# Respacing a copy, and moving preparation between the stages, in a two-layer graph kernel

### What is the reference?

```python
edge_index = jnp.stack([src, dst])
h = jnp.maximum(_layernorm(x), 0.0)
x = x + _L0_gnn_ref(h, src, dst, edge_attr_20, edge_weight, edge_attr_3, ...)
h = jnp.maximum(_layernorm(x), 0.0)
x = x + _L1_gnn_ref(h, edge_index, Wq, bq, Wkv, bkv, Wo, bo)
...
# layer 0: messages W(f_ij) * (s_j, v_j) per edge, segment_sum over idx_i, two small products
agg = jax.ops.segment_sum(x_ij, idx_i, num_segments=n)
...
# layer 1: attention over the edges of each target
q = (s @ Wq.T + bq).reshape(M, H, Dh)
kv = (s @ Wkv.T + bkv).reshape(M, H, 2 * Dh)
a = jnp.einsum('ehc,ehc->eh', q[tgt], k[src]) * scale
ex = jnp.exp(a - jax.ops.segment_max(a, tgt, num_segments=M)[tgt])
o = jax.ops.segment_sum(ex / denom[tgt] * v[src], tgt, num_segments=M)
return o @ Wo.T + bo
```

### What does the change do?

- The copy goes in 17, 10 and 13 chunks instead of 12, 16 and 12. In `step_a` a chunk comes in every second step, in `step_b` in every 1.4th; loads run two chunks ahead instead of three.
- The high and low halves of the weights, and the sorted rows of dst, are made behind the last edge tile and in the first steps of `step_b`, the halves of Wq in its steps 6 and 7.
- The links (which neighbours in the sorted dst row are equal) are made in five pieces instead of at once.
- In the attention the updated rows of the first two tiles are gathered ahead of the wait for K and V, and the first tile is normalised in `step_b`; 16 rows of the source output are stored ahead of the attention, instead of 9.

```diff
@@ -30,10 +30,10 @@
 CH = 1024
 FLAT = N * D // P
 NCH = -(-FLAT // CH)
-FIRST = 12
-IN_A = 16
+FIRST = 17
+IN_A = 10
 AHEAD = 4
-SRC_EARLY = 9
+SRC_EARLY = 16
 SRC_STEPS = 6
 SENT_AT_ONCE = 2
 YR = 7
@@ -41,7 +41,7 @@
 XR = 4
 REST = NCH - FIRST - IN_A
 BR = 4
-LEAD = 3
+LEAD = 2
 EPS = 1e-5
 Y0 = 1.0 / math.sqrt(4.0 * math.pi)
 Y1 = math.sqrt(3.0 / (4.0 * math.pi))
@@ -70,6 +70,22 @@
 def chunk_buffer(c):
 
     return c % BR if c < FIRST + IN_A else c % 2
+
+
+def chunk_of_step(first, apart, n, tau):
+
+    ks = [k for k in range(n) if first + int(apart * k) == tau]
+    return ks[0] if ks else None
+
+
+def chunk_of_a(tau):
+
+    return chunk_of_step(1, 2, IN_A, tau)
+
+
+def chunk_of_b(tau):
+
+    return chunk_of_step(2, 1.4, REST, tau)
 
 
 def chunk_use(c):
@@ -420,10 +436,11 @@
                 base_store(c, g_base, c + 1)
 
             def step_a(tau, b):
-                if 2 <= tau < IN_A + 2 - LEAD:
-                    base_load(FIRST + LEAD + tau - 2)
-                if 2 <= tau < IN_A + 2:
-                    base_store(FIRST + tau - 2, v_base, tau - 1)
+                k = chunk_of_a(tau - 1)
+                if k is not None:
+                    if k + LEAD < IN_A:
+                        base_load(FIRST + LEAD + k)
+                    base_store(FIRST + k, v_base, k + 1)
                 if isinstance(tau, int) and tau in (2, 4, 6):
 
                     eng.wait_ge(by_src.v_rank, NT // Q + 1)
@@ -447,10 +464,12 @@
                 if real(tau):
                     wait(eng, bp_st, tau - 1)
                     eng.dma_start(Pt[b][:, :], psort[bass.ds(G * tau, P), :]).then_inc(b_P[b], 16)
-                if 0 <= tau - 1 < REST:
-                    base_load(FIRST + IN_A + tau - 1)
-                if 0 <= tau - 2 < REST:
-                    base_store(FIRST + IN_A + tau - 2, g_base, FIRST + tau - 1)
+                k = chunk_of_b(tau + 1)
+                if k is not None:
+                    base_load(FIRST + IN_A + k)
+                k = chunk_of_b(tau)
+                if k is not None:
+                    base_store(FIRST + IN_A + k, g_base, FIRST + k + 1)
                 if tau == 6:
 
                     eng.wait_ge(d_wl1, 48)
@@ -563,8 +582,9 @@
                 if real(tau + AHEAD):
                     wait(eng, bv_x1, tau - 1)
                     rows_to_slot(tau + AHEAD)
-                if 0 <= tau - 2 < REST:
-                    add_bias(eng, FIRST + IN_A + tau - 2, g_base)
+                k = chunk_of_b(tau)
+                if k is not None:
+                    add_bias(eng, FIRST + IN_A + k, g_base)
                 for t in spread(tau, NT // 2):
                     scatter(table, srow_i[:, t:t + 1], slot_i[:, t:t + 1], N, g_table)
                 if tau == NT // 2:
@@ -576,6 +596,18 @@
 
             for r in range(2):
                 gather(xd[r], x, dx_i[:, r:r + 1], N, c_x[r])
+
+            def x1_rows(t):
+
+                wait(eng, c_x[t % 2], dma_count(t, t % 2))
+                wait(eng, c_xd[t % 2], dma_count(t - 2, t % 2))
+                gather(xd[t % XR], x1c, td[:, t:t + 1], EP, c_xd[t % 2])
+
+            def x_rows(t):
+
+                wait(eng, cs_hd, t - 3)
+                wait(eng, cg_y, t - 3)
+                gather(xd[t % XR], x, dx_i[:, t:t + 1], N, c_x[t % 2])
             for c in range(NCH - 2, NCH):
                 eng.wait_ge(base_out[chunk_buffer(c)], 16 * chunk_use(c))
             eng.wait_ge(v_scale, 8)
@@ -586,13 +618,16 @@
             eng.wait_ge(g_look, 2 * 16 * NT)
             for q in range(2):
                 eng.wait_ge(b_x1c[q], 8 * NT)
+            for t in range(2):
+                x1_rows(t)
 
             def step_c(tau, b):
+                if real(tau + 1) and tau > 0:
+                    x1_rows(tau + 1)
                 if real(tau):
                     t = tau
-                    wait(eng, c_x[b], dma_count(t, b))
-                    gather(xd[t % XR], x1c, td[:, t:t + 1], EP, c_xd[b])
                     if t == 0:
+                        x_rows(2)
                         for q in range(2):
                             eng.wait_ge(b_k[q], 8 * NT)
                             eng.wait_ge(b_v[q], 8 * NT)
@@ -604,11 +639,8 @@
                     wait(eng, cv_y, t - 3)
                     wait(eng, c_xd[1 - b], dma_count(t, 1 - b))
                     eng.tensor_tensor(xb[t % XR], xd[t % XR], bo_sb[:, :], ALU.add).then_inc(cg_y, 1)
-                if real(tau + 2):
-                    t = tau + 2
-                    wait(eng, cs_hd, tau - 1)
-                    wait(eng, cg_y, tau - 1)
-                    gather(xd[t % XR], x, dx_i[:, t:t + 1], N, c_x[b])
+                if real(tau + 3):
+                    x_rows(tau + 3)
                 if 1 <= tau <= SRC_STEPS:
                     for t in range(*src_rows_of(tau)):
                         src_row(t)
@@ -686,8 +718,6 @@
                                    accum_out=norm2[:, i:i + 1]).then_inc(s_norm, 1)
                 if 15 <= tau < 20:
                     key_group(sk_f, tau - 15, 2)
-                if 21 <= tau:
-                    key_group(dk_f, tau - 21, 8)
                 if tau == 13:
                     eng.wait_ge(p_norm, 1)
                     eng.activation(norm[:, :], banks[7][:, 0:3], ACT.Sqrt).then_inc(s_norm, 1)
@@ -713,9 +743,11 @@
                     wait(eng, a_scat[q], dma_count(t - 2, q))
                     eng.activation(Pt[q][:, 0:C], banks[4][:, 3 * C:4 * C], ACT.Copy,
                                    scale=rcut[:, bass.ds(t, 1)]).then_inc(as_S, 1)
-                if 19 <= tau < 22:
-                    weight_high(tau - 19, (wq_sb, wk_sb, wv_sb)[tau - 19])
             over_tiles(eng, 3, step_a, PEEL_A)
+            weight_high(1, wk_sb)
+            for g in range(2):
+                key_group(dk_f, g, 8)
+            weight_high(2, wv_sb)
             for g in range(2, NT // Q):
                 key_group(dk_f, g, 8)
             for c in range(FIRST + IN_A - BR, FIRST + IN_A):
@@ -752,6 +784,8 @@
                     wait(eng, bp_Ts, t - 1)
                     eng.activation(hs[q], XO[:, t, :], ACT.Relu, bias=nb[q][:, 1:2],
                                    scale=rstd[q][:, 1:2]).then_inc(bs_hs, 1)
+                if tau == 6:
+                    weight_high(0, wq_sb)
             over_tiles(eng, 2, step_b)
 
             def step_c(tau, b):
@@ -953,10 +987,8 @@
                     eng.wait_ge(d_dk, 16)
                     eng.wait_ge(s_keys, 6)
                     columns(dst_tiles[:, 0:P, 0], dst_tiles[:, 1:P + 1, 0], dst_tiles[:, 0:P, 1])
-                if 20 <= tau:
-                    row_group(dst_tiles[:, :, 0], tau - 20, 6, 6, 6)
             over_tiles(eng, 3, step_a, PEEL_A)
-            for g in range(3, NT // Q):
+            for g in range(NT // Q):
                 row_group(dst_tiles[:, :, 0], g, 6, 6, 6)
 
             def project(bank, h_parts, w, ks):
@@ -990,8 +1022,8 @@
                 if real(tau - 2):
                     t = tau - 2
                     if t == 0:
-                        eng.wait_ge(s_w, 3)
-                        eng.wait_ge(v_scale, 8)
+                        eng.wait_ge(s_w, 2)
+                        eng.wait_ge(v_scale, 7)
                     wait(eng, bs_hTs, t + 1)
                     wait(eng, bv_hTs, t + 1)
                     wait(eng, bv_k, t)
@@ -1008,6 +1040,8 @@
                     project(banks[6], hTs[b], 2, range(4)).then_inc(bp_v, 1)
             over_tiles(eng, 2, step_b)
             eng.wait_ge(d_wl1, 64)
+            eng.wait_ge(s_w, 3)
+            eng.wait_ge(v_scale, 8)
 
             def step_c(tau, b):
                 q = 1 - b
@@ -1213,9 +1247,9 @@
                 eng.tensor_scalar(descale[:, :], pow2[:, :].bitcast(f32), 1.0 / (W_TOP * H_SCALE), None, ALU.mult)
                 eng.tensor_scalar(w_scale[:, :], inv2[:, :].bitcast(f32), W_TOP, None, ALU.mult).then_inc(v_scale, 1)
 
-            def weight_low(i, w):
-
-                eng.wait_ge(s_w, i + 1)
+            def weight_low(n, i, w):
+
+                eng.wait_ge(s_w, n)
                 eng.wait_ge(v_scale, 5)
                 eng.scalar_tensor_tensor(w_parts[i][:, 1], w, w_scale[:, i:i + 1], w_parts[i][:, 0],
                                          ALU.mult, ALU.subtract).then_inc(v_scale, 1)
@@ -1265,18 +1299,15 @@
                     stt(M[b][:, 1, :], banks[2][:, 3 * C:4 * C], SC_B, w[1], ALU.mult, ALU.mult)
                     stt(M[b][:, 3:6, :], banks[2][:, 0:3 * C].rearrange("p (i c) -> p i c", i=3), SC_D,
                         w[3].unsqueeze(1).broadcast_to([P, 3, C]), ALU.mult, ALU.mult).then_inc(av_M, 1)
-                if 1 <= tau <= IN_A:
-                    add_bias(eng, FIRST + tau - 1, v_base)
+                k = chunk_of_a(tau)
+                if k is not None:
+                    add_bias(eng, FIRST + k, v_base)
                 if tau == 2:
                     eng.memset(ones, 1.0).then_inc(v_scale, 1)
```

(69 more changed lines are left out.)

### What did one profiled run look like?

How to read it: one execution, slowest core, us unless ns; L and a number is a source line. 1 busy time by engine, 2 the same in 40 slices (tenths; PEclk the granted TensorE clock), 3 DMA queues, 4 the chain that set the end, 5 groups by cost and what they waited for, 6 DMA issues and landing times.

```text
span 635.5 us, 8120 instructions
## 1 busy us (share of the span) xinstructions
PE 486.9 (77%) x2265; PEld 276.9 (44%) x2265; DVE 455.6 (72%) x1239; ACT 234.6 (37%) x500; POOL 353.8 (56%) x320
## 2 busy tenths in 40 slices
PE   6779485546388756887888998636799999999971
PEld 2656254435266643443444444312345444454430
DVE  8647877647568936676776666736899999999850
ACT  0635443445235733333334434212343333433210
POOL 2654677756443255654787677038667656564210
PEclk9989778777689958999999999876899999999997
DMA  5866778987776155899966437235345433442000
GB/s 127 288 180 188 232 232 329 289 195 157 189 210 240 51 171 209 250 259 297 293 228 215 151 125 273 89 115 158 128 160 161 128 119 109 132 135 90 28 30 10
DMA packets 43946, 110.75 MB, mean 174 GB/s; under 512 B 10808, under 2 KB 11764, under 8 KB 43370
## 3 DMA queue, kind: packets, MB, share of 16 engines
q1 hardware_dynamic: 26622, 68.60, 35.2%
q0 software_dynamic: 17280, 41.63, 21.7%
HBM read 63.81 MB, written 52.02 MB: 182 GB/s over the span
## 4 chain that ended last, share of the span: by engine, by line
PE 41%; DMA 16%; DVE 15%; issue 7%; ACT 5%; POOL 2%; SPq 0%; POOLq 0%; DVEq 0%; ACTq 0%
PE bank L967 16%; PE bank L1044 11%; DMA out_dram<-base 6%; DMA out_dram<-hs_o 5%; PE bank L1059 3%; PE bank L986 3%; ACT hs_o L753 2%; DMA Pt<-psort_scratch 2%; PE bank L978 2%; DVE st L1357 2%; DVE xg L1364 2%; POOL skey_scratch L498 2%; ACT hs_o L771 2%; DVE near L1305 2%; DMA psort_scratch<-Pt,rank_s 1%
## 5 line engine op out<-in xcount | busy, mean ns | idle before, releaser
L967 PE MATMUL bank<-WT,hT 128*128 128x512 f16 x480 | 111.2, 382 | 9.0 <-issue 7.5
L1044 PE MATMUL bank<-WA,hs_o 128*128 128x512 f32 x160 | 74.0, 605 | 2.9 <-ACT hs_o L771 1.2
L967 PEld LDWEIGHTS bank<-WT,hT 128*128 128x128 f16 x480 | 46.1, 99 | 60.8 <-issue 12.1
L967 PE MATMUL bank<-WT,M 128*128 128x512 f16 x240 | 60.5, 406 | 7.0 <-DVE M L1450 6.7
L357 POOL TENSOR_TENSOR base<-base,bo_rot 128x1024 f32<-128x1024 f32 (+1 forms) x18 | 40.4, 2243 | 13.5 <-DMA base<-x_dram 13.2
L498 POOL DMA_INDIRECT psort_scratch<-Pt,rank_s x20 | 21.1, 1054 | 46.1 <-DVE Pt L1248 44.3
L1044 PEld LDWEIGHTS bank<-WA,hs_o 128*128 128x128 f32 x160 | 28.8, 190 | 33.4 <-issue 28.7
L493 POOL DMA_INDIRECT XO<-x_dram,sx_i x20 | 20.6, 1032 | 37.9 <-DVE XO L1343 29.4
L967 PEld LDWEIGHTS bank<-WT,M 128*128 128x128 f16 x240 | 24.8, 109 | 35.2 <-issue 14.5
L498 POOL DMA_INDIRECT out_dram<-WA,drow_i x20 | 20.1, 1005 | 31.6 <-DVE WA L1457 27.1
L935 PE MATMUL bank<-WA,M 128*128 128x128 f32 x120 | 22.7, 339 | 17.7 <-DVE Pt L1248 17.5
(11 more groups left out here) (264 smaller groups left out, 1318.7 us busy)
## 6 DMA issues: line engine op xcount, KB each, us to landing
base<-x_dram SPq DMA_DIRECT2D x25, 512.0 KB, 5.3
out_dram<-base SPq DMA_DIRECT2D x25, 512.0 KB, 4.8
hs_o<-x_dram SPq DMA_DIRECT2D x14, 512.0 KB, 5.1
out_dram<-hs_o SPq DMA_DIRECT2D x14, 512.0 KB, 5.9
Pt<-psort_scratch SPq DMA_DIRECT2D x20, 256.0 KB, 3.5
x1c_scratch<-XO SPq DMA_DIRECT2D x20, 256.0 KB
kv_scratch<-xg SPq DMA_DIRECT2D x20, 256.0 KB, 3.2
kv_scratch<-vw_f SPq DMA_DIRECT2D x20, 256.0 KB, 3.3
```

What stands on the lines that cost most here:

```text
L967: last = eng.matmul(bank[:, :], h_parts[:, a, k * C:(k + 1) * C], w_parts[w][:, c, k, :], start=(k == 0 and i == 0), stop=(k == 3 and i == 2))
L1044: last = eng.matmul(banks[7][:, :], oT[q][:, k * C:(k + 1) * C], wo_sb[:, k, :], start=(k == 0), stop=(k == 3))
```

### What were the times without the change?

| | before |
|---|---|
| median of 3 runs | 634.72 us (633.71 to 638.59) |
| profiled execution, its own time | 637.27 us |
| its span | 635.5 us |
| granted TensorE clock, mean | 0.905 |
| TensorE busy | 486.9 us (77%) |
| VectorE busy | 455.6 us (72%) |
| ScalarE busy | 234.6 us (37%) |
| GpSimd busy | 353.8 us (56%) |
| DMA | 110.75 MB, mean 174 GB/s |

### Faster or slower?

Change in run time: -3.8%.

| | before | after |
|---|---|---|
| median of 4 runs each | 636.65 us (633.71 to 639.5) | 612.01 us (610.61 to 614.0) |
| ratio, 95% interval | | 0.9616 [0.9556, 0.9675] |
| profiled execution, its own time | 637.27 us | 612.35 us |
| its span | 635.5 us | 610.6 us |
| granted TensorE clock, mean | 0.905 | 0.926 |

The account below looks back on a forecast made before the run. The prediction took the edge stage to be held by the copy's stores and loads, and the attention steps by TensorE. Gains of 10 + 4 + 5 + 1 + 8 = 28 us gave 607 us, range 595 to 621.

Parts of the forecast that it names:

- The edge stage waits for the copy: Edge stage, 116 to 188 us: waits lie almost wholly on the copy's stores and loads, single stores up to 13.91 us.
- Seventeen chunks of 3.7 us fit into the sort and end near 81 us: Ahead of the edge stage: loads two ahead leave two stores in flight, so seventeen chunks end near 81 us instead of 72.
- The risk named beside it: Sort: seventeen chunks keep 5.3 us each, GpSimd reaches the edge stage 27 us late, kernel 637 us; slower by over 1%: 0.03.
- 10 + 4 us from the edge stage: Edge stage: 10 us from seventeen steps at 6.2 us, 4 from weight halves and dst columns leaving the last steps.
- 5 + 1 us in the cumulative stage: Cumulative stage: 5 us from removing most of the 10.36 us sorted-tile wait, 1 us net from links and moved weight halves.
- 8 us from earlier attention rows: Attention start: the first projection, at 430.91 us behind gathers that waited for V, can start 8 us earlier ahead of V.
- The attention steps stay: Attention steps: TensorE-bound, so no gain was forecast there.

### Why was the prediction right, and where its steps were off?

The prediction was 607 us, 595 to 621, and faster; measured were 612.01 us. It came out right. The main cause of the gain is one constant, the number of chunks that loads of the copy run ahead. With loads running two chunks ahead instead of three, and nothing else changed, the kernel took 0.9686 [0.9576, 0.9797] of its time before, of the 0.9616 [0.9556, 0.9675] that the whole change brought; with the whole change but loads three ahead it took 0.9963 [0.9921, 1.0005], no gain.

The mechanism: in the sort and in the edge stage the copy has four buffers, so a load three chunks ahead goes into the buffer whose store was issued one step earlier. The sync queue stops in front of that load until the store has landed, and the next store stands behind it: one store in flight at a time, and everything else in that queue waits too. In the edge stage the queue spent 101.2 us before such loads, and VectorE, which adds the bias to each chunk at a fixed place in its stream, stood 18.7 us for chunks. Two ahead, a load needs the store of two chunks back: 12.0 us of the queue's waiting with the distance alone changed, 1.8 us with the whole change, and none of VectorE's in either. That these stops of VectorE lengthened the stage, and not the other transfers that stood in the same queue, is argued and not shown apart; 18.7 us is near the 18.8 us by which the stage ended earlier.

- *The edge stage waits for the copy.* This was read rightly, but the cure was expected from less copying in the stage: fewer chunks, wider apart, so that GpSimd's pace of 6.2 us a tile would decide. This step failed in its cause. The new split and spacing gave nothing that can be measured on top of the distance (0.9684 [0.958, 0.9788] with both, 0.9686 with the distance alone and all sixteen chunks still there). The prediction used the distance only for the chunks of the sort. The sync queue's own waits name the load and the store in the edge stage too.
- *Seventeen chunks of 3.7 us fit into the sort and end near 81 us.* The mechanism, two stores in flight, was right. The chunks took 3.3 us on average, ended at 74.6 us, and the edge stage began 2.8 us later, not 9. The risk named beside it was that the seventeen chunks keep 5.3 us each, which makes GpSimd 27 us late for the edge stage and the kernel 637 us. It was real in its mechanism: with the whole change but loads three ahead the chunks came 5.6 us apart, the seventeenth ended at 98.9 us, and VectorE's third edge tile came 23 us later than in the changed kernel. That kernel took 640 us on a chip where the kernel before took 643, so the risk would have eaten the gain, but not made the kernel slower.
- *10 + 4 us from the edge stage.* The first running sum came 18.8 us earlier. The 10 was too small. It put the 18th edge tile at 186 us; VectorE took it at 176.5. Half of that is the late start that didn't come, the other half the pace, 5.9 us a tile over these seventeen steps and not the 6.2 read from five gathers. The 4 for moving the weight halves and dst rows out of the last steps was too large: from the last edge tile's first instruction to the first running sum it takes 26.1 us now and took 27.1.
- *5 + 1 us in the cumulative stage.* Measured 1.3. The step that failed is the 10.36 us wait for a sorted tile, of which the wider spacing should have removed most. It was no wait of 10.36 us: that is the length of the transfer in the chain. ScalarE stood still for it only 2.1 us, and the next running sum came about 1.8 us late, so 5 us were never there to gain. After the change ScalarE stands 0.4 us, but makes the moved high half of Wq (2.0 us) just ahead, and that running sum is as late as before. The transfer still takes 9.67 us. In both traces the 1 MB load of the output weights went out 3 us ahead of that tile's load (277.05 and 280.06 us before, 257.57 and 260.58 after), and the change left it in its place. That this makes the transfer long was not tried.
- *8 us from earlier attention rows.* Measured 5.1 up to the second attention tile. With the copy's old schedule put back and the rest of the change kept, the same stretch is as short (34.84 us, against 40.07 before), so the gain belongs to the moved preparation and not to the copy. Which of its parts gave it was not tried. The first projection did start about 10 us earlier against the last V store, but the first gather of K and V still goes out 2.9 us after that store, in both kernels (421.51 against 418.62 us, 401.42 against 398.55).
- *The attention steps stay.* They did: from the second tile to the end 177.0 us, against 176.8.

Sum of the steps as forecast: 10 + 4 + 5 + 1 + 8 = 28 us; as measured in the traces: 18.8 + 1.3 + 5.1 - 0.2 = 25.0 us. That the total came so near was partly luck, from errors of opposite sign: the edge stage was taken 5 us too small, the two later stages 8 us too large.

### What carries over to other kernels?

In a queue that issues in order, what counted here was not how far ahead a load runs but which store its buffer needs: with four buffers a load three ahead waits for the store just issued, one that runs two ahead for the store before, and the shorter distance was 3% faster. When a chain of waits names stores, look at the issuing queue's own waits before the amount of data is blamed. And the length of a transfer in the chain is not what it costs: 10.36 us on the chain were 2.1 us for which an engine stood still.

### What did the runs show of the hardware that was not expected?

With two stores of the copy in flight the DMA engines moved far more than with one. From 25 to 75 us, two windows of the sort (busy time and instructions of each engine, granted clock, DMA share, GB/s) of the kernel before and of the changed one:

```profile
25.00:50.00 25.00, 20.84 (x194) 15.96 (x193) 15.51 (x21) 10.75 (x19) 17.20 (x7) 0.93 0.60 179
50.00:75.00 25.00, 18.91 (x151) 11.99 (x149) 18.56 (x34) 11.52 (x18) 11.98 (x8) 0.91 0.70 204
```

```profile
25.00:50.00 25.00, 18.87 (x190) 14.89 (x189) 15.93 (x19) 9.51 (x17) 20.81 (x9) 0.86 0.95 322
50.00:75.00 25.00, 21.01 (x156) 12.89 (x154) 19.00 (x30) 12.50 (x18) 18.43 (x9) 0.96 0.94 325
```

The figures hold all traffic of the window, not the copy alone. With 0.60 to 0.70 of the DMA engines' time the kernel before got 179 to 204 GB/s; with two stores in flight the share is 0.94 to 0.95 and the rate 322 to 325 GB/s. The rate itself was expected: 290 to 330 GB/s, which the fullest slices of the profile before reach (288 to 329). Not expected was how little it disturbs the sort beside it: with five chunks more, the edge stage begins only 2.8 us later.
